# A one-block vision transformer: the last head's rows moved by DMA, second-attention biases as a contraction row, copies moved to ScalarE, relative-position sums in another bank, and new orders for the engines

**Profiler page.** How to read it: one execution, slowest core, us unless ns; L and a number is a source line. 1 busy time by engine, 2 the same in 40 slices (tenths; PEclk the granted TensorE clock), 3 DMA queues, 4 the chain that set the end, 5 groups by cost and what they waited for, 6 DMA issues and landing times.

```text
span 101.7 us, 1659 instructions; the slowest of 8 cores (98.3 to 101.7 us)
## 1 busy us (share of the span) xinstructions
PE 83.7 (82%) x539; PEld 73.8 (73%) x539; DVE 61.6 (61%) x183; ACT 40.6 (40%) x130; POOL 38.8 (38%) x63
## 2 busy tenths in 40 slices
PE   5955994699699958689997899599984589999980
PEld 5843983588598947588895888399862459999960
DVE  0002279933896795799878997895987970612110
ACT  0500056129544494976522230173424165533220
POOL 7300152306904908773953910202602981600000
PEclk9999999759999999999999999966999855799998
DMA  2989999202999990000000000000000000001100
GB/s 30 309 176 263 247 230 221 65 0 35 261 220 264 249 251 20 0 3 6 0 0 0 0 0 6 0 0 0 3 0 3 0 0 6 0 0 34 34 0 22
DMA packets 4284, 7.53 MB, mean 74 GB/s; under 512 B 1090, under 2 KB 2590, under 8 KB 4276
## 3 DMA queue, kind: packets, MB, share of 16 engines
q1 hardware_dynamic: 3748, 6.68, 27.3%
q10 hardware_dynamic: 528, 0.75, 3.1%
HBM read 7.20 MB, written 0.23 MB: 73 GB/s over the span
## 4 chain that ended last, share of the span: by engine, by line
PE 42%; DVE 23%; DMA 10%; POOL 8%; issue 7%; ACT 4%; SPq 2%; DVEq 0%; POOLq 0%
DMA w_v<-in_w_v 10%; PE pair L1341 6%; PE pair L1184 4%; POOL w_qk_lo L375 4%; PE pair L1172 3%; DVE w_v_hl L726 3%; DVE logits L764 2%; POOL bias L382 2%; DVE negmax L767 2%; DVE probs_t L779 2%; PE pair L1297 2%; DVE n L923 2%; PE pair L1323 2%; PE pair L1324 2%; PE pair L1282 2%
## 5 line engine op out<-in xcount | busy, mean ns | idle before, releaser
L554 ACT ACTIVATE logits<-logits,negmax 111x111 f32<-111x111 f32 (+1 forms) x24 | 8.7, 368 | 2.7 <-DVE negmax L767 2.7
L1060 PE MATMUL pair<-w_tok,x_t 128*111 128x192 f32 (+1 forms) x36 | 7.2, 349 | 2.6 <-DMA x_t<-in_x_t 2.5
L1184 PE MATMUL pair<-w_o,ctx_t 96*111 96x192 f32 (+1 forms) x48 | 8.7, 328 | 0.1
L1060 PEld LDWEIGHTS pair<-w_tok,x_t 128*111 128x111 f32 (+1 forms) x36 | 5.9, 179 | 3.7 <-DMA x_t<-in_x_t 2.0
L1184 PEld LDWEIGHTS pair<-w_o,ctx_t 96*111 96x111 f32 (+1 forms) x48 | 7.3, 165 | 0.6 <-ACT ctx_t L560 0.4
L390 POOL TENSOR_TENSOR probs<-logits,den_inv 111x444 f32<-111x444 f32 (+1 forms) x6 | 5.1, 844 | 6.8 <-DVE den_inv L772 6.8
L616 ACT ACTIVATE x_t<-pair,vecs 128x222 f32<-128x222 f32 (+1 forms) x12 | 4.6, 385 | 6.7 <-PE pair L1326 6.4
L705 DVE BATCH_NORM_STATS2 stats<-pair 111x6 f32<-111x192 f32 (+1 forms) x3 | 1.1, 361 | 9.6 <-PE pair L1064 9.6
L1341 PE MATMUL pair<-w_ff,x_t 128*111 128x192 f32 (+1 forms) x36 | 6.8, 331 | 0.0
L1172 PE MATMUL pair<-probs_t,v 111*96 111x111 f32 (+1 forms) x48 | 5.6, 258 | 1.3 <-DVE probs_t L779 1.3
L1172 PEld LDWEIGHTS pair<-probs_t,v 111*96 111x96 f32 (+1 forms) x48 | 4.9, 163 | 2.2 <-issue 1.2
(11 more groups left out here) (186 smaller groups left out, 263.6 us busy)
## 6 DMA issues: line engine op xcount, KB each, us to landing
w_qk<-in_w_qk SPq DMA_DIRECT2D x2, 384.0 KB, 8.8
w_tok<-in_w_tok ACTq DMA_DIRECT2D x2, 288.0 KB, 4.6
w_o<-in_w_o SPq DMA_DIRECT2D x1, 576.0 KB, 5.1
w_ff<-in_w_ff SPq DMA_DIRECT2D x1, 576.0 KB, 8.3
rows<-in_rows SPq DMA_DIRECT2D x1, 420.0 KB, 8.3
w_v<-in_w_v SPq DMA_DIRECT2D x2, 192.0 KB, 7.9
w_qk<-in_w_qk SPq DMA_DIRECT2D x2, 192.0 KB, 10.6
w_qk<-in_w_b SPq DMA_DIRECT2D x1, 384.0 KB, 4.8
```

Of the source, the lines that this page charges most:

```text
L554: act.activation(exp1[0:n, u, i * n:(i + 1) * n], logits[0:n, u, i * n:(i + 1) * n], ACT.Exp, bias=negmax[0:n, u, i:i + 1], accum_out=den1 ...
L1060: pe.matmul(out, x_of(g, c), w_tok[:, c], start=(c == 0), stop=False)
L1184: mm = pe.matmul(bank(WO_BANK, n, 0, E), ctx1_t[:, hd, cols(g)], w_o[:, hd], start=(hd == 0), stop=(hd == H1 - 1))
```

**Old kernel.**

| | before |
|---|---|
| time, median of 3 runs | 102.6 us |
| profiled execution, its own time | 103.44 us |
| span of its slowest core | 101.7 us (all cores 98.3 to 101.7) |
| TensorE matmuls busy | 83.7 us, 82% |
| TensorE weight loads busy | 73.8 us, 73% |
| VectorE busy | 61.6 us, 61%, 183 instructions |
| ScalarE busy | 40.6 us, 40%, 130 instructions |
| GpSimd busy | 38.8 us, 38%, 63 instructions |
| chain that ended last | TensorE 42%, VectorE 23%, DMA 10%, GpSimd 8%, issue 7%, ScalarE 4% |
| granted TensorE clock, 65 to 70 us and 80 to 85 us | 0.70 and 0.56 of full speed |

**Reference program.**

```python
h = patchify(x) @ W.T + b + pos_embed             # 36 patches of 768 values -> 192
h = concatenate([cls_tok, h], axis=1)             # 37 tokens an image
n = layernorm(h)
logits = q(n) @ k(n).T * 96 ** -0.5 + rel_bias    # 8 heads of 96; rel_bias[head, k - q] = sum of rel_emb over 96
h = h + softmax(logits) @ v(n) @ w_o              # summed over heads

x2 = layernorm(h)
normed = ln(x2) * g1 + b1
scores = sigmoid(normed @ Wr + br)
idx = top_k(-scores, 6)                           # 6 of the 37 tokens of an image
q, kk, v = normed @ Wq + bq, normed @ Wk + bk, normed @ Wv + bv     # 12 heads of 16
attn_out = softmax(q @ kk.T / 4) @ v @ Wo + bo
w = scores / (sum(scores) + 1e-6)
mix_out = (normed + scores * sum(w * normed)) @ Wm + bm
h3 = x2 + where(token in idx, attn_out, mix_out)
y = h3 + gelu((ln(h3) * g2 + b2) @ W1 + bf1) @ W2 + bf2
return h + y
```

**Change tried.**

- The fourth head. ScalarE copies all 128 partitions of the first two chunks of four heads, and a DMA moves partitions 96 to 127 to their place; VectorE copies the last third only, of the third chunk.
- Biases of the second attention. `qk2` and `vm2` get a 112th row that a DMA fills with the biases, and what multiplies them (`sel`, `probs2_t`, the new constant `ident_b`) gets a row of ones. VectorE's bias additions go; the transposes of the keys become matmuls with `ident_b`; `copy_vm2` and `copy_k2t` are on ScalarE, and the step `q2` is gone.
- The repeated 64 columns of each normalised tile are copied by ScalarE instead of computed again by VectorE.
- GpSimd takes the rests of `w_b` and `w_f` (their second parts are now loaded twice, on both halves of the partitions), the additions of epsilon, and the share of scores.
- The relative-position sums are repeated in bank 0 instead of 6, and the bias is laid in two pieces, one for each four heads, instead of three, one for each image.
- `logits` is a ring of four. `u3` and `n3` share the buffers of `u2` and `n1`. Loads are issued in another order, and the engines' lists are redone.

The diff, cut to its core:

```diff
+            def move_last_head(c):
+                q, n = divmod(c, QCH)
+                sp.wait_ge(qk_copied, c + 1)
+                sp.dma_start(qk[n * TAIL:(n + 1) * TAIL, q * QUAD + QCH], qk_all_heads[D1:, q * QUAD + n]).then_inc(qk_moved[q], 16)
...
             sp.wait_ge(rel_copied, 1)
             sp.dma_start(a["bias_sums"], rel_row[:]).then_inc(sums_written, 16)
-            sp.dma_start(w_o[:], a["w_o"]).then_inc(ld_wo, 16)
...
-            sp.dma_start(rows[:, 0:FIRST_ROWS], a["rows"][:, 0:FIRST_ROWS]).then_inc(ld_rows, 16)
+            move_last_head(0)
+            move_last_head(1)
             sp.dma_start(vecs[:], a["vecs"]).then_inc(ld_vecs, 16)
+            move_last_head(3)
+            move_last_head(4)
             sp.wait_ge(qk_lo_ready, 1)
             sp.wait_ge(qk_hl_ready, 1)
             sp.dma_start(w_b0[:], a["w_b0"]).then_inc(ld_wb, 16)
-            sp.dma_start(w_b1[:], a["w_b1"]).then_inc(ld_wb, 16)
...
+            sp.dma_start(w_b1[0:E1], a["w_b1"]).then_inc(ld_wb, 16)
+            sp.dma_start(w_b1[E1:], a["w_b1"]).then_inc(ld_wb, 16)
+            sp.dma_start(w_o[:], a["w_o"]).then_inc(ld_wo, 16)
...
-            def lay_bias(j):
+            def lay_bias(q):
                 pool.wait_ge(rep_copied, 1)
...
+                wide = [GT, QUAD, IMAGES[0], TOK]
...
             def split_w_b_lo():
                 pool.wait_ge(wb_hi_ready, 1)
                 pool.tensor_tensor(w_b_lo[:], w_b0[:], w_b_hi[:].bitcast(F32), ALU.subtract).then_inc(wb_lo_ready, 1)
+                pool.wait_ge(wb_lo_ready, 1)
+                pool.wait_ge(wb_hl_hi, 1)
+                pool.tensor_tensor(w_b_hl[E1:], w_b1[E1:], w_b_hl[E1:].bitcast(F32), ALU.subtract).then_inc(wb_hl_ready, 1)
...
+            def share_of_scores(g):
+                n = ROWS[g]
+                pool.wait_ge(mine_done, g + 1)
+                pool.tensor_scalar(total_e[0:n, g:g + 1], total[0:n, g:g + 1], 1e-6, None, ALU.add).then_inc(total_e_done, 1)
+                pool.wait_ge(total_e_done, g + 1)
+                pool.tensor_tensor(total_inv[0:n, g:g + 1], total_e[0:n, g:g + 1], inverse[0:n], ALU.pow).then_inc(total_inv_done, 1)
+                pool.wait_ge(total_inv_done, g + 1)
+                pool.tensor_tensor(share[0:n, g:g + 1], score[0:n, g:g + 1], total_inv[0:n, g:g + 1], ALU.mult).then_inc(share_ready, 1)
...
+            def repeat_n1(g):
+                n = ROWS[g]
+                act.wait_ge(n1_ready, g + 1)
+                act.copy(n1[0:n, g, E:], n1[0:n, g, E0:E]).then_inc(n1_twice, 1)
...
             def copy_qk(c):
                 act.wait_ge(qk_done, c + 1)
-                act.copy(qk[:, c // QCH * QUAD + c % QCH], pair[QK_PAIR[c]][0:D1, :, 0:LIVE]).then_inc(qk_copied_act, 1)
+                p = D1 if c % QCH == QCH - 1 else 128
+                act.copy(qk_all_heads[0:p, c // QCH * QUAD + c % QCH], pair[QK_PAIR[c]][0:p, :, 0:LIVE]).then_inc(qk_copied, 1)
...
+            def copy_last_head(q):
+                c = q * QCH + QCH - 1
                 dve.wait_ge(qk_done, c + 1)
...
+                dve.tensor_copy(qk[D1 - TAIL:D1, q * QUAD + QCH], pair[QK_PAIR[c]][D1:128, :, 0:LIVE]).then_inc(last_head_copied, 1)
...
             def repeat_bias():
                 pe.wait_ge(windows_read, 16)
                 pe.wait_ge(ld_const, 16)
-                pe.wait_ge(qk_copied_act, 2)
-                pe.wait_ge(qk_copied_dve, 2)
+                pe.wait_ge(v_copied_act, 2)
+                pe.wait_ge(v_copied_dve, 2)
...
             def scores(q, g):
                 u, n = unit(q, g), ROWS[g]
-                pe.wait_ge(qk_copied_act, QCH * (q + 1))
-                pe.wait_ge(qk_copied_dve, QCH * (q + 1))
+                pe.wait_ge(qk_copied, QCH * (q + 1))
+                pe.wait_ge(last_head_copied, q + 1)
+                pe.wait_ge(qk_moved[q], 16 * (QCH - 1))
...
             def turn_k2(g):
                 n = ROWS[g]
                 pe.wait_ge(qk2_copied, g + 1)
+                pe.wait_ge(ld_bias2, 32)
                 for k in range(2):
-                    mm = pe.transpose(y_bank(g, EH, k * n, n), qk2[0:n, g, E + k * EH:E + (k + 1) * EH], ident[0:n, 0:n])
+                    mm = pe.matmul(y_bank(g, EH, k * n, n), qk2[:, g, E + k * EH:E + (k + 1) * EH], cst("ident_b", MIXP)[:, 0:n], start=True, stop=True)
...
             queries_keys(0)
             queries_keys(1)
+            repeat_bias()
             queries_keys(2)
-            repeat_bias()
             queries_keys(3)
+            queries_keys(4)
             scores(0, 0)
-            queries_keys(4)
+            queries_keys(5)
             scores(0, 1)
-            queries_keys(5)
             scores(1, 0)
             scores(1, 1)
             turn_probs(0, 0)
+            scores(0, 2)
             probs_values(0, 0)
             turn_probs(0, 1)
-            scores(0, 2)
+            scores(1, 2)
             probs_values(0, 1)
...
+            scores2(2)
+            mix(1)
             probs_values2(1)
             project2(0)
             scatter(0)
             project2(1)
-            scores2(2)
             scatter(1)
             turn_probs2(2)
-            mix(2)
+            values_mix2(2)
             probs_values2(2)
```

More of the change, by code:

```diff
@@ L54 @@
 CONST, _at = {}, 0
-for _name, _n in (("ident", 128), ("flip", GT), ("apart", GT), ("same", GT), ("lower", GT), ("slot", GS), ("headq", HC), ("head", HC)):
+for _name, _n in (("ident", 128), ("flip", GT), ("apart", GT), ("same", GT), ("lower", GT), ("slot", GS), ("headq", HC), ("head", HC), ("ident_b", GT)):
     CONST[_name] = (_at, _at + _n)
@@ L82, in vit_block @@
         vecs = sb("vecs", [128, VEC_COLS])
-        bq, bk = vecs[0:EH, 0:2], vecs[0:EH, 2:4]
-        br, b_ff1 = vecs[:, 4:5], vecs[:, 5:]
+        br, b_ff1 = vecs[:, 0:1], vecs[:, 1:]
         br_neg = sb("br_neg", [128, 1])
-        rows = sb("rows", [MIXP, len(ROWNAMES), E])
-        g1, b1, w_r, _, _, g2, b2, b_ff2 = (rows[0:GT, n] for n in range(len(ROWNAMES)))
-        bv_none = rows[0:GT, 3:5].rearrange("p a e -> p (a e)")
+        rows = sb("rows", [GT, len(ROWNAMES), E])
+        g1, b1, w_r, g2, b2, b_ff2 = (rows[0:GT, n] for n in range(len(ROWNAMES)))
         warm = sb("warm", [128, 128])
         gelu_of_zero = sb("gelu_of_zero", [128, 1])
-        power = sb("power", [GT, 2])
+        power, inverse = sb("power", [GT, 2]), sb("inverse", [GT, 1])
         eps2_a, eps2_b = sb("eps2_a", [GT, 2]), sb("eps2_b", [GT, 2])
@@ L127, in vit_block @@
         UNITS = len(ORDER)
-        RING = 3
-        logits = sb("logits", [GT, UNITS, QUAD * GT])
+        RING, LOGITS = 3, 4
+        logits = sb("logits", [GT, LOGITS, QUAD * GT])
         exp1 = logits
@@ L161, in spent @@
             return flat.rearrange("p (g n) -> p g n", g=shape[0])
-        qk2, vm2 = spent(GT, G, 2 * E), sb("vm2", [MIXP, G, 2 * E])
+        qk2, vm2 = (sb(n, [MIXP, G, 2 * E]) for n in ("qk2", "vm2"))
         k2_t = sb("k2_t", [EH + 3, G, 2, GT])
-        q2 = sb("q2", [EH, G, 2, GS])
         q2_heads = sb("q2_heads", [EH + 3, G, 2, HS[0]])
@@ L168, in vit_block @@
         negmax2, den2, den2_inv = (sb(n, [HS[0], G, 2]) for n in ("negmax2", "den2", "den2_inv"))
-        probs2_t, own = spent(GT, G, 2 * HS[0]), spent(EH, G, 2 * HS[0])
+        probs2_t, own = sb("probs2_t", [MIXP, G, 2 * HS[0]]), spent(EH, G, 2 * HS[0])
         ctx2_t = sb("ctx2_t", [EH + 1, G, 2, WIDE])
@@ L332, in _ @@
             sp.dma_start(w_f0[:], a["w_f0"]).then_inc(ld_f1, 16)
-            sp.dma_start(w_f1[:], a["w_f1"]).then_inc(ld_f1, 16)
+            sp.dma_start(w_f1[0:E1], a["w_f1"]).then_inc(ld_f1, 16)
+            sp.dma_start(w_f1[E1:], a["w_f1"]).then_inc(ld_f1, 16)
+            sp.dma_start(k2_t[EH:], a["mask_k"]).then_inc(ld_masks, 16)
+            sp.dma_start(q2_heads[EH:], a["mask_q"]).then_inc(ld_masks, 16)
+            sp.wait_ge(bias2_padded, BIAS2_PADS)
+            sp.dma_start(qk2[GT:MIXP], a["b_qk2"]).then_inc(ld_bias2, 16)
+            sp.dma_start(vm2[GT:MIXP], a["b_vm2"]).then_inc(ld_bias2, 16)
+            sp.dma_start(w_o2[0:EH], a["w_o2"][0:EH]).then_inc(ld_wo2, 16)
+            sp.dma_start(w_o2[EH:], a["w_o2"][EH:]).then_inc(ld_wo2, 16)
+            sp.dma_start(rows[:, FIRST_ROWS:], a["rows"][:, FIRST_ROWS:]).then_inc(ld_more_rows, 16)
             sp.dma_start(w_ff2[:], a["w_ff2"]).then_inc(ld_ff2, 16)
@@ L375, in split_w_qk @@
                 pool.tensor_tensor(w_qk_lo[:, q], w_qk0[:, q], w_qk_hi[:, q].bitcast(F32), ALU.subtract).then_inc(qk_lo_ready, 1)
-            def lay_bias(j):
+            def lay_bias(q):
                 pool.wait_ge(rep_copied, 1)
[L379 to L382, removed]
+                pool.wait_ge(ld_const, 16)
+                wide = [GT, QUAD, IMAGES[0], TOK]
+                pool.tensor_tensor(bias[:, heads(q)].rearrange("p h (j k) -> p h j k", j=IMAGES[0]), bias_rep[:, heads(q)].unsqueeze(2).broadcast_to(wide),
```

(192 more changed lines are left out.)

278 lines of the change are left out of this document (132 added, 146 removed).

**After the run.** The edit cost 6.7% of the run time.

The kernel after the change took 109.87 us (median of 4 runs, 109.25 to 111.21), beside 102.47 us for the kernel before (median of 4 runs). The ratio is 1.067, with a 95% interval of 1.052 to 1.083. The profiled execution has a span of 107.1 us on its slowest core (103.7 to 107.1).

What follows compares the result with a forecast made beforehand. TensorE, busy 82% of the span, was taken as the bound, with only its gaps closable where the change acts. The terms -0.8 - 2.6 + 0.6 gave -2.8 us, so 99.8 us, range 96.5 to 103.3.

Steps and rivals of the forecast that it cites:

- The work moved off VectorE: Copies, weight splits and bias additions go to ScalarE and GpSimd: 10 to 13 of VectorE's 61.6 us, little reaching the end.
- TensorE's waits for copied heads, for turned probabilities and for the second softmax: Waits of 1.4, 1.3 and 2.0 us shorten through a hidden DMA, freer VectorE and new orders: 2.6 of 4.7 us gained.
- Earlier relative-position sums: Before the first logits, sums come earlier and only half the bias is laid first, shortening bias additions' wait: 0.8 us gained.
- The price of fuller matmuls and GpSimd's chain of shares: Full matmuls replacing transposes, one more contraction row and GpSimd's share chain: 0.6 us added.
- The strongest way to the other side: GpSimd's about 10 us more and later weights hold up probabilities, then second attention: 104.5 us; slower by over 2%, 0.14.

**Why the prediction was wrong.**

The prediction was 99.8 us, faster by 2.7%; the kernel took 109.87 us against 102.47, slower by 6.7% by the ratio. The main cause is one load and its place: the row vectors went from 112 to 111 partitions, so that at the end of the loads only about three of the 16 DMA engines were busy (share 0.19 to 0.21, 74 GB/s; on 112 partitions 0.73 and 223 GB/s). The second of them landed at 54.6 us, GpSimd waited 6.8 us for it, because an addition that reads these rows now stood in its list ahead of the probabilities, and TensorE waited 5.5 us for those. With GpSimd's addition moved down its list, and nothing else changed, the loss is gone: 101.95 us, a ratio of 0.987 to the kernel before. With the tile back on 112 partitions, and nothing else changed, the ratio is 0.997, but only five of eleven runs were that fast, and the median of all was 104.55 us against 102.83.

Step by step:

- **The work moved off VectorE, estimated at 10 to 13 us.** Right: 61.6 us became 50.4 us.
- **TensorE's waits for copied heads, for turned probabilities and for the second softmax, 4.7 us, of which 2.6 were counted.** They shrank by 4.0 us, to 0.7. New ones, which the sum did not have, took a good part of it back: in the run with the addition moved, TensorE waited 1.9 us for the selection of the chosen tokens (0.5 us before the change), and 0.6 us each for the copy of the repeated relative-position sums, for a copied context tile and for a copy now on ScalarE; two waits of 0.6 us that the kernel before had are gone. The last projection matmul of the first attention starts at 59.1 us there, in the mean of the eight cores, and at 61.3 us before the change. About 1.8 us of that is order and no gain: the new list has behind that matmul the first group's values and turned keys of the second attention and two small steps of the second group, which stood ahead of it before.
- **Earlier relative-position sums, 0.8 us.** Not tested alone, and no gain of that size shows. The bias additions are off the path: no engine waits for them after the change, where VectorE waited 0.5 us before. But TensorE now waits 0.6 us for the copy of these sums. The last matmul of the queries-and-keys chunks starts at 34.6 us in the mean of the eight cores, at 35.2 us in the run with the addition moved, which is the same kernel up to there, and at 35.7 us before; of this, about 0.7 us is one unit's logits, which the new list has behind that chunk instead of ahead of it.
- **The price of fuller matmuls and GpSimd's chain of shares, 0.6 us.** Not separated by any run.
- **The strongest way to the other side that was named: GpSimd's 10 us more, and weights loaded later, hold up the probabilities; 104.5 us.** This is the step that failed. Its direction and place were right: GpSimd's busy time grew by 9 us, and TensorE did wait for its probabilities. But it was priced as a question of GpSimd's load and of late weights, at 104.5 us, and all of slower by over 2% got a chance of 0.14. GpSimd's work was not the trouble: at 48.0 us busy it cost nothing once the addition was moved. What stopped it was a wait for a DMA inside its fixed list. The prediction did not follow what stands behind each wait there, and it did not read the change of a partition count as a change of a transfer.
- **The clock.** The sum had no term for it. Seven of eight cores kept the full clock from 50 to 65 us where the gap was filled with matmuls, and all eight were at 0.50 to 0.75 from 55 to 65 us where it was not. Filling it took the ratio from 1.067 to 1.045, about 2.3 us. An estimate agrees: busy time times the missing share of the clock, summed over stretches of 1 us of the slowest core, is 8.8 us after and 6.5 us before, 2.3 us more. With the wait of 5.5 us that makes 7.8 us, against a loss of 7.4 us.

The Trainium skill, "TensorE: Matmul & The Clock Gate", section "What's actually happening", states that TensorE's default is the throttled clock and that activity releases it. The traces agree on the fall: after the 5.5 us without matmuls the clock went from 2.4 to 1.2 GHz, and with the gap filled it did not. The release came late here: on the slowest core the clock stayed at 1.2 GHz until about 74 us, though TensorE was busy from 60 us on.

So with the addition moved the rest of the change is worth 1.3% (0.4% to 2.1%), about half of the 2.8 us that were forecast, and perhaps not by the forecast way. In the profiled executions the mean span of the eight cores fell by 2.7 us, from 100.0 to 97.3 us, but the slowest, which makes the time, by 1.7 us, from 101.7 to 100.0 us; its clock was 0.93 in the mean where two others had 1.00. The same clock estimate, in the mean of the eight cores, fell from 5.1 to 2.5 us, as much as the mean span. It can overstate, as a faster TensorE may only wait elsewhere: filling the gap took 5.0 us off this figure (7.7 to 2.7) and 2.0 us off the mean span. So how much of the gain came through closed waits, and how much through the clock, stays open. Open too is how much of the loss the held train made: with the moves of the last head issued by ScalarE, so that the train started earlier, its slow tail ended 4 to 5 us earlier, but TensorE waited 4.9 us for the moves and the ratio was 1.040. The two cures together were not run.

**What to carry to other kernels.**

A partition count is also a transfer's shape: look at which counts a change touches, and keep a spare partition when it brings the count back to a multiple of 16, as 112 was here. In an engine's fixed list, nothing whose input comes by a late DMA may stand ahead of something short that others wait for; check each wait of a new list against the landing of what it waits for. Price a possible stall by what stands behind it, and add the clock that TensorE loses if it idles for microseconds.

**What the runs showed of the hardware.**

- With a load of 111 partitions of 2.3 KB, the end of the train ran on about three of the 16 DMA engines (share 0.19 to 0.21), at 74 GB/s; on 112 partitions it ran at 223 GB/s. The load issued at 37.9 us took 14.9 us, the one at 41.4 us 13.2 us, and the one on 112 partitions, issued at 41.1 us, at most 9.2 us. Moving the slow load forward by 3.5 us brought 1.8 us; that its few engines are also behind with their part of the other loads would explain it, but no run shows it.
- A DMA of 74 KB from SBUF to SBUF landed 2.0 us after its issue on a free queue, and after 7.8 us (median of four) with weight loads under way from another engine's queue.
- A wait of 5.5 us in TensorE was followed by about 20 us at half clock (54 to 74 us on the slowest core) although TensorE was busy nearly all the time from 60 us on. With the rows on 112 partitions, a wait of 1.6 us on the slowest core was followed by about 16 us at half clock (54 to 70 us).
